# Graph attention over a dense 8192-node adjacency: identity made on VectorE, adj asked for early, weights and sums moved to GpSimd, f1 rows spread at the block change

**Trace summary.** How to read it: one execution, slowest core, us unless ns; L and a number is a source line. 1 busy time by engine, 2 the same in 40 slices (tenths; PEclk the granted TensorE clock), 3 DMA queues, 4 the chain that set the end, 5 groups by cost and what they waited for, 6 DMA issues and landing times.

```text
span 703.1 us, 23539 instructions
## 1 busy us (share of the span) xinstructions
PE 630.9 (90%) x10470; PEld 623.2 (89%) x10470; DVE 603.3 (86%) x1033; ACT 567.7 (81%) x596; POOL 244.6 (35%) x324
## 2 busy tenths in 40 slices
PE   2777999899989999899989999899989998899960
PEld 2667889899989999899989999899989998899860
DVE  1698999799978999789978998789978997788986
ACT  1575889799969998799969997889969996699900
POOL 3597112343334224623334224523434314410200
PEclk9979999999999999999999999999999999999995
DMA  6999999999999999999999999999999999999800
GB/s 154 106 107 107 107 108 107 107 107 108 107 128 107 108 107 128 108 107 108 108 128 107 108 107 128 107 108 107 108 127 108 107 108 128 107 108 107 78 29 16
DMA packets 74406, 74.96 MB, mean 107 GB/s; under 512 B 2624, under 2 KB 74304, under 8 KB 74304
## 3 DMA queue, kind: packets, MB, share of 16 engines
q0 software_dynamic: 67584, 67.12, 101.2%
q1 hardware_dynamic: 4816, 4.49, 2.2%
q10 hardware_dynamic: 1904, 1.84, 0.8%
HBM read 272.66 MB, written 2.10 MB: 391 GB/s over the span
## 4 chain that ended last, share of the span: by engine, by line
PE 82%; DVE 12%; issue 4%; another core or an unknown queue 1%; ACT 0%; POOL 0%; DVEq 0%; POOLq 0%; ACTq 0%
PE acc L852 62%; PE turned L836 16%; DVE edges L585 2%; DVE edges L579 2%; PE turned L786 2%; DVE seen L619 2%; PE acc L814 1%; DVE hcol L537 1%; PE acc L807 1%; DVE sums L531 1%; DVE sums L240 1%; DVE parts L241 1%; DVE sums L600 0%; ACT signs L448 0%
## 5 line engine op out<-in xcount | busy, mean ns | idle before, releaser
L448 ACT ACTIVATE signs<-f1row,f2huge 128x1024 fp8e4<-128x1024 f32 x512 | 541.7, 1143 | 22.6 <-DVE edges L579 21.1
L852 PE MATMUL acc<-parts,edges 128*128 128x130 f16 x8192 | 523.4, 222 | 23.1 <-DVE sums L600 13.8
L852 PEld LDWEIGHTS acc<-parts,edges 128*128 128x128 fp8e5 x8192 | 487.3, 99 | 27.0 <-issue 20.5
L579 DVE TENSOR_TENSOR edges<-turned,signs 128x512 int32<-128x512 int32 x256 | 175.3, 685 | 66.8 <-PE turned L836 63.0
L619 DVE TENSOR_TENSOR seen<-seen,marks 128x512 int32<-128x512 int32 x256 | 199.1, 778 | 0.0
L369 POOL DMA_DIRECT2D marks<-in_adj_dram x128 | 96.7, 758 | 293.7 <-DVE seen L619 196.8
L585 DVE TENSOR_TENSOR edges<-turned,edges 128x512 int32<-128x512 int32 x256 | 174.4, 681 | 0.0
L836 PE MATMUL turned<-ident,marks 128*128 128x128 bf16 x2048 | 160.1, 222 | 11.6 <-DMA marks<-in_adj_dram 5.0
L836 PEld LDWEIGHTS turned<-ident,marks 128*128 128x128 bf16 x2048 | 127.9, 100 | 14.5 <-DVE f1row L531 5.2
L423 ACT COPY raw<-acc 128x390 f32<-128x390 f32 (+1 forms) x24 | 9.2, 457 | 60.9 <-PE acc L852 60.9
L248 POOL TENSOR_TENSOR sums<-raw 128x520 f32<-128x520 f32 x7 | 7.8, 1113 | 39.3 <-DVE sums L600 31.2
(11 more groups left out here) (120 smaller groups left out, 237.7 us busy)
## 6 DMA issues: line engine op xcount, KB each, us to landing
marks<-in_adj_dram POOLq DMA_DIRECT2D x128, 512.0 KB, 54.6
edges<-in_x_dram SPq DMA_DIRECT2D x1, 2048.0 KB, 8.7
xin<-in_x_dram SPq DMA_DIRECT2D x8, 256.0 KB, 8.2
out_dram<-dev ACTq DMA_DIRECT2D x7, 256.0 KB, 8.6
out_dram<-dev SPq DMA_DIRECT2D x1, 256.0 KB, 2.2
w_in<-in_L_gnn_W_dram SPq DMA_DIRECT2D x2, 16.0 KB, 7.2
a_in<-in_L_gnn_a_dram SPq DMA_DIRECT2D x1, 0.5 KB, 5.8
```

What stands on the lines that cost most here:

```text
L448: nc.scalar.activation(signs8[:, d % 4, :, c], f1row[:, side], ACT.Relu, bias=f2huge[:, 2 * d + c:2 * d + c + 1], scale=HUGE, saturate=Fal ...
L579: nc.vector.tensor_tensor(pos32[:, d % 4], turned32[:, d % 2], signs32[:, d % 4], ALU.bitwise_and) \
L852: last = nc.tensor.matmul(at(kind, k), made[:, d % 4, P * k:P * k + P, c], parts[:, t, kind], start=(d == 0 and c == 0 and k == k0), stop= ...
```

**Starting point.**

| | before |
|---|---|
| device time, median of 3 runs | 705.05 us (704.57 to 705.41) |
| the profiled execution: device time | 705.02 us |
| the profiled execution: span of the trace | 703.1 us |
| TensorE (PE) busy | 630.9 us, 90% |
| VectorE (DVE) busy | 603.3 us, 86% |
| ScalarE (ACT) busy | 567.7 us, 81% |
| GpSimd (POOL) busy | 244.6 us, 35% |
| DMA | 74.96 MB, 107 GB/s; HBM read 272.66 MB |

**Reference program.**

```python
h = x @ W
f1, f2 = h @ a[:64, 0], h @ a[64:, 0]
e = leaky_relu(f1[:, None] + f2[None, :], 0.01)
e = where(adj > 0, e, -1e12)
h_prime = softmax(e, axis=1) @ h
y = x + elu(h_prime)
out = (y - mean(y)) / sqrt(var(y) + 1e-5)      # along the 64 features
```

**Change tried.**

- The identity is made by VectorE from a ramp, its transpose and a comparison, and no longer by GpSimd. W and a are loaded from ScalarE's queue; GpSimd asks for adj as soon as W has landed.
- Two neighbouring chunks share one DMA of 8 KB runs of int32, except the first two chunks of the first block and the last two of the last; a pair is asked for again once both chunks are free.
- VectorE makes the weights of the first two column blocks of each kind and of the rest of the first chunk's kind 0; GpSimd makes all others, ahead of asking for the second block's rows. It also makes the sum of h (by halving) and the sum of squares.
- In the first block the first eight steps leave out the look, and every third later step does two.
- f1 of the next block is spread into accumulator banks of the low sums at the block change, as they come free, and not into `turned` in steps 2 and 4. The high banks are read once the high products are done.
- x stays on the chip in a tile of its own; the eight loads of a block's rows are gone.

```diff
+    adj_halves = adj.rearrange("(s g p e) w -> s g p e w", p=P, g=2, e=HALF)
...
+        marks = sb("marks", [P, CH // 2, T, 2 * COLS], U8)
...
-                sp.dma_start(flat(xin), x_rows[bass.ds(s, 1)].rearrange("s p g w -> p (s g) w")).then_inc(xin_loaded, 16)
...
-            sp.dma_start(w_in[0:F, :], W).then_inc(w_loaded, 16)
-            sp.dma_start(w_in[F:2 * F, :], W).then_inc(w_loaded, 16)
-            with nc.allow_non_contiguous_dma(reason="128 numbers"):
-                sp.dma_start(a_in[:, :], a.rearrange("(c f) o -> f (c o)", c=2)).then_inc(a_loaded, 16)
-            for s in range(S):
-                rows_in(s)
...
-            nc.gpsimd.memset(ident[:], 0.0).then_inc(pool_own, 1)
-            pool.wait_ge(pool_own, 1)
-            nc.gpsimd.affine_select(out=ident[:], in_=ident[:], compare_op=ALU.not_equal, fill=1.0, base=0,
-                                    pattern=[[-1, P]], channel_multiplier=1).then_inc(pool_own, 1)
-            pool.wait_ge(pool_own, 2)
-            nc.gpsimd.tensor_copy(ident16[:], ident[:])
             nc.gpsimd.memset(wblk[:], 0.0)
             nc.gpsimd.memset(h[:, :, F:F1], 1.0).then_inc(consts_ready, 1)
...
+            def load(s, c, chunks):
                 if s:
-                    pool.wait_ge(turned_done, ((s - 1) * CH + c + 1) * D)
-                    pool.wait_ge(seen_made, ((s - 1) * CH + c + 1) * D + 1)
+                    pool.wait_ge(turned_done, ((s - 1) * CH + c + chunks) * D)
+                    pool.wait_ge(seen_made, ((s - 1) * CH + c + chunks) * D + 1)
+                left = COLS * (c % 2)
                 for half in range(2):
-                    rows = slice(HALF * half, HALF * half + HALF)
...
+                    made = end_loaded[alone_at(s, c)][half] if chunks == 1 else adj_loaded[c // 2][half]
+                    nc.gpsimd.dma_start(marks4[:, c // 2, HALF * half:HALF * half + HALF, left:left + COLS * chunks],
+                                        adj_halves[s, half, :, :, COLS * c:COLS * (c + chunks)]).then_inc(made, 16)
+            pool.wait_ge(w_loaded, 32)
+            for c in range(2):
+                load(0, c, 1)
+            for c in range(2, CH, 2):
+                load(0, c, 2)
...
-            for c in range(CH):
-                if c:
-                    pool.wait_ge(parts_ready[1], c)
-                weigh(nc.gpsimd, link, 1, B * c, B * c + B).then_inc(parts_ready[1], 1)
+            pool.wait_ge(parts_ready[0], 1)
+            pool.wait_ge(parts_ready[1], 1)
+            weigh(nc.gpsimd, link, 1, 2, B).then_inc(parts_ready[1], 1)
+            for c in range(1, CH):
+                for kind in range(2):
+                    pool.wait_ge(parts_ready[kind], c + 1)
+                    weigh(nc.gpsimd, link, kind, B * c, B * c + B).then_inc(parts_ready[kind], 1)
...
+            def sum_of_h():
+                half = NB // 2
+                link(nc.gpsimd.tensor_tensor(tree[:], h[:, 0:half], h[:, half:NB], ALU.add))
+                link(fold(half, F1))
+                nc.gpsimd.partition_all_reduce(hsum[:, 0], tree[:, 0], P, RADD).then_inc(hsum_ready, 1)
...
+                for i in range(4):
+                    rows = h[:, part * i:part * i + part, 0:F]
+                    into = slice(0, part) if i == 0 else slice(part, 2 * part)
+                    link(nc.gpsimd.tensor_tensor(tree[:, into, 0:F], rows, rows, ALU.mult))
...
+                    if s == 0 and c == 2:
+                        sum_of_h()
+                    if s == 2 and c == 7:
+                        sum_of_squares()
...
+                        link(nc.gpsimd.tensor_tensor(rows, rows, num, ALU.add))
                         pool.wait_ge(exp_ready, s)
-                        nc.gpsimd.tensor_tensor(xin[:], xin[:], below, ALU.add).then_inc(y_ready, 1)
+                        nc.gpsimd.tensor_tensor(rows, rows, below, ALU.add).then_inc(y_ready, 1)
...
-                    if s + 1 < S:
-                        load(s + 1, c)
+                    if s + 1 < S and alone_at(s + 1, c) is not None:
+                        load(s + 1, c, 1)
+                    elif s + 1 < S and c % 2:
+                        load(s + 1, c - 1, 2)
...
+            act.dma_start(w_in[0:F, :], W).then_inc(w_loaded, 16)
+            act.dma_start(w_in[F:2 * F, :], W).then_inc(w_loaded, 16)
+            with nc.allow_non_contiguous_dma(reason="128 numbers"):
+                act.dma_start(a_in[:, :], a.rearrange("(c f) o -> f (c o)", c=2)).then_inc(a_loaded, 16)
...
+            def exps():
+                act.wait_ge(shift_ready, 1)
+                nc.scalar.activation(q[:, 0], f12[:, :, 1], ACT.Exp, bias=fmax[:, 1:2])
+                nc.scalar.activation(q[:, 1], f12[:, :, 1], ACT.Exp, bias=fmax[:, 2:3], scale=SLOPE).then_inc(q_ready, 1)
...
+                    if s == 0 and d == 0 and c == 1:
+                        exps()
...
-                        if d == 0 and not last:
-                            next_f1(s)
-                        if d == 1 and first:
+                        if d == 9 and first:
...
-                    if first:
-                        if c:
-                            act.wait_ge(squares_ready, c)
-                        nc.scalar.activation(dev[:], h[:, B * c:B * c + B, 0:F], ACT.Square,
-                                             accum_out=squares[:, c:c + 1]).then_inc(squares_ready, 1)
...
-                for g in (4 * i + 2, 4 * i + 3):
-                    taken(dve, number["h", g])
-                nc.vector.tensor_reduce(hcol[:, i], h[:, NB // 4 * i:NB // 4 * (i + 1)].rearrange("p t f -> p f t"), AX_X,
-                                        ALU.add).then_inc(hcol_ready, 1)
...
+            nc.vector.memset(ident[:], 0.0)
+            link(nc.vector.memset(ramp[:, 0, 0:1], 0.0))
+            for w in (1, 2, 4, 8, 16):
+                link(nc.vector.tensor_scalar(ramp[:, 0, w:2 * w], ramp[:, 0, 0:w], float(w), None, ALU.add))
+            link(nc.vector.transpose(ramp[:, 1], ramp[:, 0]))
+            link(nc.vector.tensor_tensor(eye[:], ramp[:, 0], ramp[:, 1], ALU.is_equal))
+            for i in range(P // 32):
+                rows = slice(32 * i, 32 * i + 32)
+                last = copy(ident[rows, rows], eye[rows, :])
+            link(last)
+            copy(ident16[:], ident[:]).then_inc(ident_ready, 1)
...
-            weigh(nc.vector, link, 0, 0, 2).then_inc(parts_ready[0], 1)
+            for kind in range(2):
+                weigh(nc.vector, link, kind, 0, 2).then_inc(parts_ready[kind], 1)
...
-                dve.wait_ge(main_done, s * ND + ND)
+                dve.wait_ge(pos_done, s + 1)
...
-                     f1wide[:, 0]).then_inc(f1row_taken, 1)
+                     acc[:, AB + 2 * half]).then_inc(f1row_taken, 1)
...
+            def look(n):
+                c, i = n // D % CH, n % D
+                dve.wait_ge(seen_made, n + 1)
+                left = COLS // 4 * (c % 2)
+                both = seen[:].rearrange("p (t w) -> p t w", t=2)
+                nc.vector.tensor_tensor(both, both, marks32[:, c // 2, 2 * i:2 * i + 2, left:left + COLS // 4], ALU.bitwise_or) \
+                    .then_inc(seen_made, 1)
...
+                        if first and d == 0:
                             without_sign(s, d)
                             dve.wait_ge(parts_ready[0], 1)
                             weigh(nc.vector, link, 0, 2, B).then_inc(parts_ready[0], 1)
-                            look(s, c, i)
+                        elif first and d < LATE:
+                            without_sign(s, d)
                         else:
-                            look(s, c, i)
+                            for _ in range(2 if first and d % 3 == LATE % 3 else 1):
+                                look(looked[0])
+                                looked[0] += 1
                             without_sign(s, d)
-                        if i == 1 and first and c + 1 < CH:
-                            dve.wait_ge(parts_ready[0], c + 2)
-                            weigh(nc.vector, link, 0, B * c + B, B * c + 2 * B).then_inc(parts_ready[0], 1)
-                        if i == 2 and first and c < 4:
-                            quarter(c)
+                        if first and d == 3:
+                            shifts()
+                        if first and d == 6:
+                            extremes()
                         if c == 3 and i == 0 and not first:
                             dve.wait_ge(ratio_ready, s)
                             split()
...
-                        if d == 1 and not first:
+                        if d == 0 and not first:
                             take_high(s - 1)
-                        if d in (3, 5) and not last:
-                            take_f1(s, (d - 3) // 2)
-                    if c == CH - 1 and first:
...
-            pe.wait_ge(consts_ready, 1)
+            pe.wait_ge(ident_ready, 1)
...
+            def next_f1(s, half):
```

(153 more changed lines are left out.)

69 lines of the change are left out of this document (12 added, 57 removed).

**Forecast.** Two nearly tied supplies, TensorE's work and adj, were taken as bounds: TensorE 679.8 - 2 - 11 - 14 = 653, kernel 678; adj at its old rate 695, less if longer runs help. 684 us was taken between them, range 672 to 698.

**Effect.** The edit saved 1.1% of the run time.

The changed kernel takes 697.77 us (median of 4 runs, 696.25 to 698.34) against 704.82 us before: ratio 0.9892, 95% interval 0.988 to 0.9904, about 7 us less. 684 us had been forecast.

What follows compares the result with a forecast made beforehand.

Steps and rivals of the forecast that it cites:

- TensorE alone: TensorE's work without waits for adj: last products at 653 us after savings of 2, 11 and 14, kernel at 678 us.
- adj at its old rate: Supply of adj at 107 GB/s: started 6.5 us earlier, x's loads gone, last chunk near 657, kernel at 695 us.
- the term for the doubled runs: adj's DMAs with runs twice as long: 0 to 5% of each packet's time saved, up to 30 us.
- The start of adj: First issue of adj, at 12.06 us before, waits for W alone and comes near 5.5, winning 6.5 us.
- x kept on chip: Supply of adj during the kernel: seven loads of x less give perhaps 4 us.
- The first products with the edge masks: Start of TensorE's main products: at 33 us in place of 35.1, 2 us won.
- The blocks were to lose 2 us each: Seven block changes on TensorE: taking the high banks a step earlier gives back nearly 2 us each, 14 in all.
- The first block was to shrink: First block, VectorE nearly full: without seven weighings and four sums of 2 us, 82 us in place of 93.

**Why the prediction was wrong.**

The direction and the frame held: two supplies, that of TensorE's work and that of adj, and the later one sets the time. The size did not: 684 us forecast, 697.8 measured. TensorE alone was to bring the kernel to 678 us, adj at its old rate to 695, and 684 was taken between them for a faster adj.

- **Main cause of the measured outcome.** The supply of adj sets the end. With one half of adj's rows left unloaded from the second block on, the same kernel takes 673.8 us; with the old supply (short runs, late start, x loaded again) and every other edit in place it takes 706.0, beside 704.6 for the kernel before. The 7 us won are what reached the end of a last landing 14.8 us earlier (667.7 to 653.0).
- **The step that failed** is the term for the doubled runs: they "may save 0 to 5% of each packet's time, up to 30 us, and then TensorE's side decides", and 684 as a middle. The packets' time did fall, by more than that, and the supply hardly gained. The queue of adj before, in the changed kernel, and in it with one chunk to a DMA again (packets, MB, share of 16 engines' span):

```profile
q0 software_dynamic: 67584, 67.12, 101.2%
q0 software_dynamic: 35904, 67.11, 96.2%
q0 software_dynamic: 67584, 67.12, 102.5%
```

Of spans of 703.1, 695.5 and 695.1 us these are 711.5, 669.1 and 712.5 us for each engine: 6% less with the long runs. But 1 MB of adj lands every 9.77 us with runs of 8 KB and took 9.91 with 4 KB (medians), 1.4%, and with single chunks put back the last landing was only 7.2 us later. The packets of an engine overlap: together they were 1.12 times its time before and 1.06 times after, so time saved on each packet is not time saved on the stream. 9.77 us for 1 MB are 107 GB/s written and four times as much read, 429 GB/s; with 4 KB it was 423. The Trainium skill ("DMA: Bandwidth & Descriptors", Specifications) gives 435 GB/s as the ceiling of the path over which the sixteen DMA engines reach SBUF. The rate read lies just under that number, but only a quarter of it is written to SBUF, so no run here shows that this ceiling is what holds it; what does stays open. With 7 us and not 30 from the runs, adj's side was the later one, and the forecast had to go by it and not by the middle.
- **A cost that was not named: the pair as the unit of arrival.** TensorE can begin the first chunk of a pair only when the second has landed too. With pairs its last wait for adj ended at 633.3 us, for the fifth and sixth chunks of the last block together; with single chunks it could begin the fifth at 630.3. With single chunks the last products end 12.1 us after the last landing (672.2 against 660.1), with pairs 19.4 us (672.4 against 653.0). What the long runs gave the supply, 7.2 us, this took back: the kernel with single chunks takes 697.1 us, the one with pairs 697.8.
- **The start of adj.** adj is asked for as soon as the weight matrix W has landed. That was put 6.5 us earlier, at 5.5 us. W landed only near 7.9 us although its queue no longer holds x, so adj was asked for at 8.09, 4 us earlier than before. Holding it back by 4.5 us cost 2.9 us.
- **x kept on chip** was put at 4 us of supply. The eight loads put back moved the last landing by 4.0 us and the time by 3.6 us: right.
- **Near 695 by luck in part.** The sum with adj's old rate gave 695, with 10.5 us from start and x and nothing from the runs. These two gave 8 us, and the runs' 7.2 us were cancelled by a cost that the sum did not hold.
- **TensorE's side: right sum, wrong terms.** The first products with the edge masks were forecast at 33 us and came at 31.1. The blocks were to lose 2 us each. The second went from 76.7 to 75.0. With half the supply the fifth and sixth took 75.0 in place of 78.3 and 78.5, with a granted clock of 1.00 in place of 0.98. The first block was to shrink from 93 to 82 us and stayed at 94. The weighings and sums moved from VectorE to GpSimd slowed VectorE's looks there (the ORs of all bytes of adj into `seen`), from 0.68 us to 1.4 and once to 5.16, in all from 25.4 to 40.8 us, while its operations with an input in PSUM kept their time. Cut to 16 words, 0.16 us alone, a look beside GpSimd's addition of 4.6 us still took 4.4. The Trainium skill ("GPSIMD Engine Reference", Specifications) says that GpSimd shares its SBUF interfaces with VectorE, and that VectorE's instructions with two SBUF inputs contend. The look is one, and the trace agrees. The last products were forecast at 653 for TensorE alone; with half the supply they ended at 649.3.
- **The first block's loss hardly matters here.** With VectorE's looks there cut to 16 of 512 words, the block change came 9.5 us earlier and the kernel was 0.3% faster, about 2 us; the rest went into waits for adj.

Over the kernel with single chunks the effects add up: asking for adj 4.8 us later and the 4.0 us of x are 8.8, and with both put back the last landing comes 8.7 us later (660.1 to 668.8), the last products 8.7 us later (672.2 to 680.9) and the time goes from 697.1 to 706.0. With pairs the late start costs only 2.9 us, for a last landing 3.4 us later; why not all of its 4.5 us arrive was not separated.

**What to carry to other kernels.**

When a load stream keeps its DMA engines full, count its bytes over its measured rate, add its start and the work that must follow the last landing that somebody waits for, and forecast by that sum; here the compute edits were worth nothing until it was beaten. Take the rate from landings and not from the time of single packets, which overlap. A larger transfer unit delays the first use as it lowers the packet cost, so price both: here they cancelled. Before moving element-wise work from VectorE to GpSimd, look which of VectorE's remaining instructions have two SBUF operands.

**What the runs showed of the hardware.**

- A VectorE OR of 128x512 int32 words with both inputs in SBUF took 0.68 us alone, about 1.4 beside GpSimd operations of 1.1 to 1.5 us, and 5.16 beside one of 4.61 us; an AND with one input in PSUM kept 0.68 us throughout. The OR of 128x16 words took 0.16 us at its shortest and 4.4 us beside an addition of 4.62 us on GpSimd.
- Doubling the contiguous run of a DMA that turns int32 into bytes, from 4 to 8 KB read, lowered the time per MB written from 9.91 to 9.77 us only, while the summed time of its packets fell by 6%.
- A 256 KB store from a hardware queue took 7.5 to 8.4 us to land beside the full stream of adj with 4 KB runs, and 10.3 to 10.8 us beside the one with 8 KB runs; 2.1 us after the stream had ended.
- The sixteen parts of one transfer land together at first (within 1.2 us at the second pair) and 10 us apart at the end: those of the last chunk from 643.0 to 653.0 us. The slowest part sets the landing. With half the supply, where the queue is not full, those of the last one came within 0.3 us. Why they drift was not tried.
